# Two-layer transformer on one core: TensorE waits for the scaled sums of the first FFN bank by bank

**Profile.** How to read it: one execution, slowest core, us unless ns; L and a number is a source line. 1 busy time by engine, 2 the same in 40 slices (tenths; PEclk the granted TensorE clock), 3 DMA queues, 4 the chain that set the end, 5 groups by cost and what they waited for, 6 DMA issues and landing times.

```text
span 905.4 us, 11025 instructions
## 1 busy us (share of the span) xinstructions
PE 863.1 (95%) x4017; PEld 412.5 (46%) x4017; DVE 589.0 (65%) x870; ACT 488.5 (54%) x614; POOL 341.9 (38%) x197
## 2 busy tenths in 40 slices
PE   7999999999997999699899999989999999999996
PEld 4556444444443444244345554434444444444444
DVE  1477978888998799968685867688831432242245
ACT  4778787777875787577652445777730322022110
POOL 0454645769556756486573200345500000000000
PEclk9999999999999999899999999999999999999999
DMA  9950822412143043511320000242110011000101
GB/s 348 416 241 0 312 66 56 68 50 70 36 88 91 32 97 73 133 33 33 70 65 1 1 1 0 54 84 53 32 33 1 18 31 47 0 1 1 47 35 58
DMA packets 84149, 65.08 MB, mean 72 GB/s; under 512 B 75392, under 2 KB 76416, under 8 KB 81280
## 3 DMA queue, kind: packets, MB, share of 16 engines
q1 hardware_dynamic: 83520, 63.34, 24.1%
q10 hardware_dynamic: 576, 1.05, 0.4%
HBM read 42.09 MB, written 4.19 MB: 51 GB/s over the span
## 4 chain that ended last, share of the span: by engine, by line
PE 59%; DVE 16%; DVEq 10%; issue 7%; ACT 3%; POOL 3%; DMA 2%; SPq 1%; ACTq 0%; POOLq 0%
PE bank L1089 12%; PE bank L1080 12%; PE bank L1174 12%; DVEq L1397 8%; DVE big L1396 4%; PE bank L965 4%; PE bank L1146 4%; DVE w_reg L1358 3%; PE bank L1017 3%; PE bank L998 3%; PE bank L1040 3%; PE bank L977 2%; DVE sring L1376 2%; PE bank L1009 1%; PE bank L949 1%
## 5 line engine op out<-in xcount | busy, mean ns | idle before, releaser
L1089 PE MATMUL bank<-x_reg,big 128*128 128x512 f16 x1040 | 243.8, 381 | 12.2 <-DVE sring L1376 5.9
L1080 PE MATMUL bank<-x_reg,big 128*128 128x512 f16 x1040 | 242.5, 379 | 0.4 <-ACT sring L781 0.4
L1089 PEld LDWEIGHTS bank<-x_reg,big 128*128 128x128 fp8e4 (+1 forms) x1040 | 101.3, 98 | 138.8 <-DVE sring L1376 8.3
L1080 PEld LDWEIGHTS bank<-x_reg,big 128*128 128x128 fp8e4 (+1 forms) x1040 | 101.9, 98 | 125.6 <-issue 4.4
L632 POOL TENSOR_TENSOR attn<-sring,attn 128x512 f16<-128x512 f32 x64 | 106.6, 1666 | 105.9 <-ACT attn L791 101.8
L1146 PE MATMUL bank<-big,attn 128*128 128x512 fp8e4 x512 | 123.9, 386 | 8.8 <-POOL attn L632 5.3
L781 ACT ACTIVATE sring<-bank,g_sc 128x512 f32<-128x512 f32 x108 | 73.1, 677 | 99.4 <-PE bank L1080 99.2
L1396 DVE TENSOR_TENSOR big<-big,attn 128x1408 f32<-128x1408 f32 x44 | 84.9, 1929 | 0.6
L1376 DVE SCALAR_TENSOR_TENSOR sring<-bank,u_sc,sring 128x512 f32<-128x512 f32 x74 | 54.5, 736 | 46.6 <-PE bank L1089 25.8
L1146 PEld LDWEIGHTS bank<-big,attn 128*128 128x128 f16 x512 | 49.9, 99 | 73.1 <-POOL attn L632 10.7
L613 POOL TENSOR_SCALAR attn<-big 128x1408 uint8<-128x1408 f32 x36 | 66.7, 1854 | 29.0 <-ACT attn L765 18.6
(11 more groups left out here) (173 smaller groups left out, 1061.4 us busy)
## 6 DMA issues: line engine op xcount, KB each, us to landing
big<-w_in SPq DMA_DIRECT2D x24, 704.0 KB, 4.3
big<-gate_T_in SPq DMA_DIRECT2D x4, 1024.0 KB, 11.3
big<-up_T_in SPq DMA_DIRECT2D x4, 1024.0 KB, 21.7
x_nat<-x_nat_in SPq DMA_DIRECT2D x4, 1024.0 KB, 22.1
big<-down_T_in SPq DMA_DIRECT2D x4, 1024.0 KB, 19.8
x_reg<-x_T_in SPq DMA_DIRECT2D x3, 1024.0 KB, 19.8
out<-x_nat SPq DMA_DIRECT2D x3, 1024.0 KB, 3.9
x_reg<-x_T_in ACTq DMA_DIRECT2D x4, 256.0 KB, 6.0
```

The lines of the kernel that those rows point to most:

```text
L1080: m = pe.matmul(gate_ps(n)[:, :], w, x, start=(i == 0), stop=(i == len(ops[0]) - 1))
L1089: m = pe.matmul(up_ps(n)[:, :], w, x, start=(i == 0), stop=(i == len(ops[1]) - 1))
```

**Starting point.**

| what | value |
|---|---|
| median of 3 runs | 907.23 us (906.46 to 909.02) |
| the profiled execution: its time, its span | 907.18 us, 905.4 us |
| mean granted clock of PE | 0.991 |
| PE busy | 863.1 us (95%) |
| DVE busy | 589.0 us (65%) |
| ACT busy | 488.5 us (54%) |
| POOL busy | 341.9 us (38%) |
| chain that ended last | PE 59%, DVE 16%, DVE's queue 10% |

**Task.**

```
x = layernorm(x + attn0(x))
x = layernorm(x + ffn0(x))     # out = (silu(x Wg) * (x Wu)) Wd, weights sign(w) * (|w| > 0.7 mean|w|) * scale
x = layernorm(x + attn1(x))
x = layernorm(x + ffn1(x))     # weights quantised and dequantised by blocks (NF4)
```

**Change tried.** PE's wait for all four scaled banks at the start of a batch becomes one wait for each bank, ahead of the first matmul that writes it. `scale_y` takes bank 3 first and then 0, 1, 2, except for the last batch. `max_row`, which writes Y[3], waits for bank 3 alone. POOL's adds wait for all four banks of the batch, since the count no longer names a bank.

```diff
+Y_ORDER = (3, 0, 1, 2)
...
# pool, add_x
                 for t in tiles:
-                    pool.wait_ge(ff[0].y_rd, TT * b + t + 1)
+                    pool.wait_ge(ff[0].y_rd, TT * (b + 1))
...
# PE, down0
                 elif j == 0:
-                    pe.wait_ge(f.y_rd, 4 * b)
                     if b in (1, 3):
+                        pe.wait_ge(f.y_rd, 4 * (b - 1) + Y_ORDER.index(3) + 1)
                         max_row(b // 2)
                 wait_lo(pe, 0, n)
                 for part, ring in enumerate((hring, lring)):
                     for t in range(TT):
+                        if j == 0 and b and part == 0:
+                            pe.wait_ge(f.y_rd, 4 * (b - 1) + Y_ORDER.index(t) + 1)
                         if j == 0 and b in (1, 3) and part == 0 and t == 3:
                             pe.wait_ge(v_max, b // 2 + 1)
...
# DVE, scale_y
-                for t in range(TT):
+                for t in Y_ORDER if b < B - 1 else range(TT):
                     TTo(xs[b][:, t * H:(t + 1) * H], Y[t][:, :], sc_bc[:, :], ALU.mult).then_inc(ff[0].y_rd, 1)
```

**After the run.** Change in run time: -0.29%.

The kernel with the change took 904.77 us (median of 11 runs, 903.16 to 906.25), the kernel before beside it 907.23 us (median of 11 runs, 904.93 to 909.95). The ratio is 0.9971, with a 95% interval of 0.9960 to 0.9982: about 2.6 us faster, 1.6 to 3.6 us by the interval. Measured again on one chip with the experiments, the ratio was 0.9974 (0.9961 to 0.9986).

A forecast was written before the change was run, and what follows sets the result against it. TensorE sets the pace almost alone, stopping only when VectorE is late. Batch 2 (0.65 to 1.8 us) and batch 3 (1.4 us and somewhat more) sum to likely 2.9 us, less 0.4 us: 904.7 us, range 902.4 to 907.6 us.

The forecast's parts named there:

- the wait that costs nothing: GpSimd's adds after the scalings: they start well after them, so their stricter wait for all four banks costs 0 us.
- the sum: Batch 2 and batch 3 starts of the down product together: 2.2 to 3.7 us gained, likely 2.9 us.
- a clock at batch 3 that was given no size: Batch 3's start: somewhat more than 1.4 us gained if the low clock (0.61 granted) is shortened; no size.
- the release at batch 2: Batch 2's start: first bank about 1.85 us earlier, three of eight products done by the fourth release, worth 0.65 to 1.2 us.
- the clock as a question of the stop's length: Batch 2's start: gain up to 1.8 us if the shorter stop no longer lowers the clock.
- batch 3: Batch 3's start: maxima's product moves into the scalings, products end near 384.6 us against about 386.0 us, gaining 1.4 us.
- the five products: Batch 3's start: five products at 0.45 us, from 382.4 us after the read of the maxima, end near 384.6 us.
- the loss further on: Beyond the batch starts: VectorE or a transfer may be late again; 0.4 us taken off the gain.
- The other side: Batch starts: sparse first products keep the low clock and lateness shifts; 1.7 us per boundary, near 908.5 us; no separate chance.
- The rival: Batch starts: products one per 0.62 us keep TensorE's clock low for another batch of products; near 908.5 us; no separate chance.
- Its second half: At the next tile: the early start only shifts which engine is late; no size or chance of its own.

**Why the prediction came out near, and which steps missed.**

**The main cause.** PE stands still for less time at two batch starts of the first FFN, because DVE's scalings release its banks one by one. Its two stops, 3.44 and 5.41 us (8.85 us together), fell to 2.33 and about 3.65 us, some 2.8 us less, in all three traces that hold the whole change (one of them has one more wait on POOL and lost time elsewhere, see below), and the kernel became 2.6 us faster (ratio 0.9971, 0.9960 to 0.9982) and, measured again, 2.4 us (0.9974, 0.9961 to 0.9986). Taking parts away agrees with it, though the intervals overlap. With the scalings put back into the order 0 to 3, so that the stop of 5.41 us stays, the stops fell by 1.7 us and the time by 1.5 us (0.5 to 2.5). With the maxima's product early but all four banks awaited before the first down matmul, the stops fell by 0.75 us and the time by 0.9 us (-0.2 to 2.1). With the start of batch 3 changed alone, the stops fell by 1.7 us and the time by 0.6 us, with an interval (-0.8 to 2.1) too wide to say more. Only the first of these three intervals leaves out zero. How the gain divides between the two starts is not settled.

**Right: the place, the direction, and the wait that costs nothing.** The forecast took its gain from PE's waits for the last scaling at batches 2 and 3, put the sum at 2.9 us less 0.4 us, and named 904.7 us; 904.77 us was measured. That the two agree to 0.1 us is luck. It said that GpSimd's stricter wait is free: its adds began at 290.99 and 384.91 us, where the scalings had ended near 287.6 and 379.7 us. No run took this part alone. The near total hides terms that missed both ways. The bounds of the sum, 2.2 and 3.7 us, are also wider apart than the terms that had a size (0.65 + 1.4 and 1.8 + 1.4 us, or 2.05 and 3.2 us); what is left over stood for a clock at batch 3 that was given no size. And DVE was not nearly full around these starts, as the forecast had it: the page before shows 6 to 9 tenths in the slices around them, and DVE was busy for 1.84 us of the 6 us from 382 us on.

**Wrong: the release at batch 2.** The forecast said that the first bank comes 1.85 us earlier there and that three of the eight down products are done when the fourth scaling ends. But the new order 3, 0, 1, 2 holds at batch 2 too, so bank 0, which PE writes first, is scaled second, and bank 2, its third, is scaled last. The stop fell by 1.11 us and only two products go ahead. With the clock at full speed in both, the way from the up product ahead of the stop to the next one took 8.80 us (two traces with batch 2's start unchanged) and 8.36 us after: 0.44 us, where 0.65 to 1.2 us was said. With the clock low in both it took 10.08 and 10.48 us in the two traces of the kernel before and 9.71 and 9.78 us in two with the whole change. With the order 0 to 3 the stop was 1.74 us and this way, at the low clock, 9.26 us.

**Wrong: the clock as a question of the stop's length.** The forecast gave batch 2 up to 1.8 us if a shorter stop no longer lowers the clock. The first traces seemed to say so: a granted clock of 0.72 between 286 and 292 us before and 1.00 after, and 1.72 us gained at this start. More traces took it away. Behind the same 3.44 us stop the clock fell in both traces of the kernel before (0.72) and stayed at 1.00 in two other kernels whose batch 2 starts in the same way. Behind 2.33 us it stayed in one trace and fell in two, and it fell behind 1.74 us. Eight matmuls take 1.9 us in the one case and 2.5 to 4.0 us in the other, more than the change itself moves at this start. The Trainium skill, "TensorE: Matmul & The Clock Gate", Part 1, says that the number of slow matmuls with which one and the same kernel starts varies from run to run. These traces show such a variation in the middle of a kernel (2.48 us and 3.18 us for the same eight matmuls in two traces of the kernel before), so one trace each of before and after can't price the clock.

**Mis-sized: batch 3.** The forecast put the gain there at 1.4 us, by five products at the low clock after the fourth scaling, and a little for the clock. Measured from the up product ahead of the stop to the gate product behind it, 11.31 us became 9.49 us (1.82 us less). The mis-sized term is the five products: when the read of the maxima ended, at 380.11 us, the eight products had 1.85 us to go (to 381.96 us) and not 5 x 0.45 us = 2.25 us, and the read had ended about 0.1 us earlier behind the scalings than forecast. At the low clock (0.43 us a matmul) and with DVE's 0.62 us a bank, PE lost next to nothing by following DVE: from the maxima's product to the gate product it took 4.00 us before and 3.98 us after. To the next up product 13.38 us became 11.22 us, and 11.24 and 11.22 us in the two other traces with the whole change: 2.15 us less, or 2.95 us less than the 14.18 us in the second trace of the kernel before. The granted clock between 378 and 388 us was 0.83 in the three traces with the whole change and 0.66 in both of the kernel before. When this start was changed alone the clock there was 0.66 and the way 12.73 us, so about 1.5 us of the gain hangs on the clock; whether the change lifts the clock or chance did is open.

**Mis-sized: the loss further on.** The forecast took off 0.4 us for a place where VectorE is late again. The mechanism is there and larger: at the up product of the last tile but one of the first FFN, PE's wait for DVE grew from 1.92 us to 2.82, 2.83 and 2.76 us in the three traces with the whole change, 0.9 us given back. The traces show where DVE lost it. Behind batch 3's start of the first trace after, PE and DVE did the same work 4.35 us earlier than in the trace before, but POOL only 3.34 us earlier, having worked without a stop from 384.9 to 403.0 us. So DVE began an accumulation of a weight stripe (the running sum from which the second FFN's weights are made) 1.53 us after the start of one of POOL's adds, which takes 2.54 us, and took 2.50 us (2.49 and 2.44 us in the other two traces with the whole change). In both traces of the kernel before it began as POOL's add ended and took 1.61 and 1.62 us. DVE's lead fell from 4.35 to 3.46 us there, and PE met this later as its longer wait. When batch 3's start was changed alone, and gave PE only 0.65 us, POOL kept up, the accumulation took 1.61 us, and the wait stayed at 1.94 us. So 0.9 of the 1.5 us that the faster clock behind batch 3 gave was lost again.

**The other side.** The rival said that the first products, 0.62 us apart, keep PE at the low clock longer and bring 908.5 us. With the whole change the granted clock behind batch 3's stop was higher in all three traces (0.83 against 0.66), and the time was 904.77 us. Its second half did occur: the early start shifted which engine is late further on, for 0.9 us.

**What the traces leave open.** 0.44 us at batch 2, 2.15 us at batch 3 and 0.9 us given back make about 1.7 us; with the second trace of the kernel before at batch 3 (2.95 us) they make 2.5 us. The medians say 2.6 and 2.4 us, with lower ends of 1.6 and 1.3 us, so how much of the time is the clock's stays open. An idea of mine fell on the way: that the change makes DVE's last accumulation of a weight stripe slower (2.51 us for 1.62 us), since POOL's bias adds start before it. The length of 2.51 us was also there in a second trace of the kernel before, and 1.62 us in a second trace of the change; the long one costs about 1.0 us at the end of the span, and nothing here shows that the change makes it more frequent. Holding the adds back did bring 1.62 us, but they then ran into four DVE adds, which took 3.58 us instead of 2.5 us, PE waited 1.0 us longer and its next six matmuls took 4.54 us instead of 2.84 us, and the time went to 907.7 us (ratio 0.9993, 0.9981 to 1.0005).

**What to carry to other kernels.**

Where one engine waits for a row of results of another and uses them one by one, let it wait for each, and produce first what it needs first: here the stops shrank by 2.8 us and the time by about as much. Work out the order by the last bank and not only by the first, at every place where it applies; the order that served the row of maxima at batch 3 cost batch 2 one product of head start (9.71 and 9.78 us from up product to up product, against 9.26 us with the order 0 to 3, all at the low clock). The order 0 to 3 for batch 2's start and 3, 0, 1, 2 for batch 3's was not tried. An engine that is off the critical path can still take gain back: look at where its operations now meet those of the engine that is waited for. When the effect is below 0.5% of the time, take more than one trace of each kernel before pricing a clock change or an odd long instruction: two traces of the same changed kernel took 8.36 and 9.71 us for the way across batch 2's start, where the change is worth 0.44 us.

**What the runs showed of the hardware that was not expected.**

- The clock behind the same stop is not the same from trace to trace: after 3.44 us it was 1.00 in two traces and 0.72 in two (mean granted clock from 286 to 292 us), worth 1.3 to 1.7 us from up product to up product (8.80 against 10.08 and 10.48 us).
- DVE's last addition of two SBUF operands takes 1.62 us alone and 2.51 us when a POOL add was already running; begun 0.64 us before POOL's first add (466.05 against 466.69 us) it still took 1.62 us. So it is in all eight traces: DVE began first in four (1.62 us) and POOL in four (2.51 to 2.60 us). The Trainium skill, "SBUF — State Buffer", section "Who interferes with whom", says that a VectorE instruction with two SBUF inputs contends with a GpSimd instruction that reads SBUF, and that the order of issue decides which one is blocked. These traces agree, and the difference of 0.9 us is about the rest of the POOL add that was running (1.36 us each, less 0.40 us in the first trace of the change).
- A wait added to POOL alone, far from PE, took most of the gain back (907.7 against 905.8 us on the same chip): the overlap of POOL's adds with DVE moved from one accumulation to four adds ahead of a PE stop.
